# Layer two of a spline graph network: diagonal features by one VectorE product, and products with one operand in PSUM

## The chip, the cores and the metric

One core of a Trainium2 chip. The metric is the device time of one execution in microseconds. The program is one launch; all work is in single precision except for some one-hot matrices in bf16.

## What is computed

A graph of 3125 nodes (32 features each) and 100000 edges with three attributes. Three spline convolutions run over the same edges; the last has attributes moved by a per-node vector that comes from the second layer.

```python
def spline_basis(pseudo):            # KS = 5, D = 3, K = 125, S = 8
    pos = pseudo * (KS - 1)
    i0 = jnp.clip(jnp.floor(pos), 0, KS - 2).astype(jnp.int32)
    frac = pos - i0
    basis = jnp.prod(jnp.where(combos[None] == 1, frac[:, None, :], 1.0 - frac[:, None, :]), axis=-1)
    idx = jnp.sum((i0[:, None, :] + combos[None]) * strides[None, None, :], axis=-1)
    return (basis, idx)

def spline_conv(x, row, col, basis, idx, W, b):
    z = jnp.einsum('ni,kio->nko', x, W).reshape(N * K, Fout)
    gathered = z[col[:, None] * K + idx]
    msg = jnp.einsum('es,eso->eo', basis, gathered)
    out = jax.ops.segment_sum(msg, row, num_segments=N)
    deg = jax.ops.segment_sum(jnp.ones_like(msg[:, 0]), row, num_segments=N)
    return out / jnp.maximum(deg, 1.0)[:, None] + b

h = jax.nn.elu(spline_conv(ones, row, col, basis, idx, stn1_w, stn1_b))   # 1 -> 64
h = jax.nn.elu(spline_conv(h, row, col, basis, idx, stn2_w, stn2_b))      # 64 -> 64
h = jax.nn.elu(h @ stn3_w + stn3_b)
t = h @ stn4_w + stn4_b
new_pseudo = jnp.clip(pseudo + t[col] - t[row], 0.0, 1.0)
y = spline_conv(x, row, col, *spline_basis(new_pseudo), conv_w, conv_b)   # 32 -> 32
out = layernorm(x + y)
```

## The kernel before

**Placing the edges** (`place_edges`, up to about 1170 us) writes a record of every edge (three attributes, number of its source, target and so on) to a slot: nodes lie in 25 blocks of 128, each node has 32 slots, and edges beyond the 32nd of a node go to "mini" tiles of 16 groups of 8. It is not touched.

**Layer one** (`first_layer`, L592). The feature is 1, so a sum of basis values per node suffices. VectorE makes the hat functions of the three attributes in `make` (L716), which calls `ramps` (L565): four `tensor_scalar` operations give knees, one `scalar_tensor_tensor` (STT, L575) takes their differences for all three attributes, one more (L579) scales the first by the record's ROW word. Then `cross` (L724) multiplies attribute 0 by attribute 1 into `hat01` (product L728). GpSimd multiplies the third attribute by a mask of the node's place (L832, `hat2`). TensorE adds both up over the edges (`add`, L864), ScalarE copies the sums (L955), TensorE multiplies by weights (`weigh`, L873) and transposes (`turn`, L882). After the mini tiles comes a loop of 12 passes over pairs of blocks. In each pass VectorE also spreads one earlier batch of surplus sums (`spread_piece`, L752: `ov_hot` L755, `ov_hi` L756, `ov_spread` L758), and TensorE adds it (L890).

**Layer two** (`conv`, L1092). A block has 32 tiles of 128 edges, in 8 units of 4 tiles. Per unit:

- GpSimd gathers the features of the sources from DRAM, one indirect DMA per tile (L1514), four parts of 8 tiles per block, into `feat`, which holds two blocks. Its list of indices is a cast (L1508). Mini tiles have gathers of their own (L1528, cast L1522), 8 per pair of blocks. A pass of the loop is a pair: a first block with 8 minis, 72 gathers in all with the second.
- VectorE makes the 125 basis values of every edge (`cross`, L1197: `hat01` by the third attribute, 128x500).
- ScalarE sets the features apart by node (`set_apart`, L1300): four copies of 32 partitions x 256 (L1314) put each quarter of the partitions into its own columns of `apart`, whose other places were cleared at the start (L1184). It also copies 32 other words of each feature row (`x_part`, L1305) that SyncE stores for layer three.
- TensorE multiplies basis by `apart` (L1404) into `agg_ps`, ScalarE copies that to `agg` (L1320).

`basis`, `apart` and `agg_ps` have two buffers each. After the 8 units of a block TensorE multiplies `agg` by the weights (`weigh`, L1422, 128 matmuls) and transposes (`turn`, L1430), both with a copy by ScalarE behind. Mini tiles (`mini`, L1222 on VectorE, product L1230 by `of_half`) have a weights pass of their own (`weigh_o`); what they give is spread by VectorE in `spread_out` (L1233: `hot_o`, `hi_o`, product L1240) and added in four steps (L1460, L1244). `prepare` (L1202) makes the hats of the next block. The order of units (u) and minis (r) is written out:

```python
    FIRST = [("u", 0), ("u", 1), ("r", 0), ("r", 1), ("u", 2), ("u", 3), ("r", 2), ("r", 3), ("u", 4), ("u", 5),
             ("r", 4), ("r", 5), ("r", 6), ("r", 7), ("u", 6), ("u", 7)]
```

The block 24 (`LONE`) is done ahead of the loop of 12 pairs. Each engine runs its own list in order, and semaphores tie them. GpSimd's `take` (L1503) waits until the features of the block before last have been set apart and copied; `take_minis` (L1518) waits for ScalarE's copy of the mini features (`x_mini`, L1339), which stands at the end of ScalarE's `first`, behind the units 6 and 7.

**Layer three** (`last_conv`) works on other tiles, with gathers of its own (L1765). It is not touched.

## Time and profile before

| | us |
|---|---|
| median of 3 runs | 3310.06 (3305.13 to 3311.7) |
| the profiled execution | 3308.2 |
| its span (first to last instruction) | 3306.2 |
| GpSimd busy | 2153.5 (65%) |
| TensorE busy (matmul) | 2048.0 (62%) |
| VectorE busy | 1510.3 (46%) |
| ScalarE busy | 1459.5 (44%) |
| granted TensorE clock, mean | 0.808 |

The span runs from the first to the last instruction; the execution's time has 2.0 us around it. In the profile PE is TensorE's matmul, PEld its weight load, DVE VectorE, ACT ScalarE, POOL GpSimd, SP SyncE; L1404 is a line of the kernel. "Idle before" is the idle time of an engine ahead of an instruction, with an arrow to what ended it; "issue" means that nothing that the profile shows was waited for. A busy time of an indirect DMA is what GpSimd spends on issuing it, not the transfer.

### The profile page before, as it was taken

How to read it: one execution, taken by the hardware profiler on the slowest of the kernel's cores; microseconds unless marked ns; L12 is line 12 of the kernel's file. 1: busy time of each engine (PE TensorE's matmuls, PEld its weight loads, DVE VectorE, ACT ScalarE, POOL GpSimd, SP SyncE). 2: the span in 40 equal slices, each digit the busy share in tenths (PEclk: the TensorE clock that was granted, in tenths of full speed). 3: DMA queues.
4: the chain of work that ended last, by engine and by line, in shares of the span. 5: the costliest groups of instructions: out<-in, count | busy, mean ns of one | idle time of the engine just before them, and what ended most of it. 6: DMA issues, size and time to landing. Idle time of an engine off the chain costs nothing. (4 is left out here: it accounts for less than half of the span.)

```text
span 3306.2 us, 71785 instructions
## 1 busy us (share of the span) xinstructions
PE 2048.0 (62%) x24791; PEld 1670.2 (51%) x24791; DVE 1510.3 (46%) x4300; ACT 1459.5 (44%) x2603; POOL 2153.5 (65%) x2136
## 2 busy tenths in 40 slices
PE   3364445435444037467777777777777747889886
PEld 2363344434434024245555555555555536777775
DVE  9864345444434129522232223223222237777775
ACT  6243233223223033245555545555554625666664
POOL 0077777777777734267777777777777515777772
PEclk9966666566666558688999989898999968999998
DMA  2000000000000020122222222222222112222221
GB/s 93 1 3 3 3 3 3 3 3 3 3 3 3 3 48 0 35 44 46 53 52 51 47 52 51 47 52 51 52 47 52 46 14 28 29 28 30 30 28 20
DMA packets 217219, 95.89 MB, mean 29 GB/s; under 512 B 194306, under 2 KB 197736, under 8 KB 216804
## 3 DMA queue, kind: packets, MB, share of 16 engines
q0 software_dynamic: 63904, 47.85, 8.5%
q1 hardware_dynamic: 152892, 42.98, 5.7%
q8 instruction: 143, 2.34, 0.3%
q10 hardware_dynamic: 260, 2.56, 0.2%
q14 instruction: 20, 0.16, 0.0%
HBM read 68.62 MB, written 25.00 MB: 28 GB/s over the span
## 5 line engine op out<-in xcount | busy, mean ns | idle before, releaser
L537 POOL DMA_INDIRECT slots<-record,slot_i x784 | 761.6, 971 | 403.7 <-issue 246.9
L1514 POOL DMA_INDIRECT feattwo<-table,index x800 | 809.0, 1011 | 257.8 <-issue 237.8
L1404 PE MATMUL agg_pstwo<-aparttwo,basistwo 128*125 128x256 f32 x1600 | 455.1, 439 | 233.5 <-ACT aparttwo L1314 191.1
L1404 PEld LDWEIGHTS agg_pstwo<-aparttwo,basistwo 128*125 128x125 f32 x1600 | 335.9, 218 | 348.8 <-issue 290.7
L407 PE MATMUL row_bc<-ident,col_row 128*128 128x128 f32 x791 | 157.3, 361 | 454.9 <-ACT col_lo_b L379 453.5
L1765 POOL DMA_INDIRECT t_far<-t_nodes,t_index x296 | 358.2, 1210 | 90.2 <-issue 90.2
L407 PEld LDWEIGHTS row_bc<-ident,col_row 128*128 128x128 f32 x791 | 130.6, 195 | 460.4 <-issue 460.0
L1197 DVE TENSOR_TENSOR basistwo<-hat01two,uptwo 128x500 f32<-128x500 f32 x200 | 133.9, 680 | 483.7 <-PE agg_pstwo L1404 482.0
L378 ACT COPY col_row<-row 128x7 f32 (+1 forms) x113 | 22.3, 197 | 698.8 <-DVE junk L470 651.9
L1314 ACT COPY aparttwo<-feattwo 32x256 f32<-32x256 f32 x800 | 321.0, 401 | 9.6
L1422 PE MATMUL rows_pstwo<-aggtwo,wttwo 125*64 125x64 f32 x9728 | 292.1, 222 | 42.0 <-ACT aggtwo L1320 26.4
L1422 PEld LDWEIGHTS rows_pstwo<-aggtwo,wttwo 125*64 125x64 f32 x9728 | 288.0, 138 | 59.7 <-issue 59.7
L420 PE MATMUL lookup<-places,hot_t 128*128 128x50 f32 x1568 | 253.6, 327 | 41.7 <-ACT hot_t L395 41.7
L1320 ACT COPY aggtwo<-agg_pstwo 125x1024 f32<-125x1024 f32 x200 | 202.4, 1012 | 171.1 <-PE agg_pstwo L1404 167.7
L420 PEld LDWEIGHTS lookup<-places,hot_t 128*128 128x128 f32 x1568 | 243.9, 244 | 50.1 <-issue 48.2
L2127 PE MATMUL agg_ps<-apart,basis 128*125 128x128 f32 x1600 | 216.6, 293 | 51.2 <-DVE basis L1876 51.0
L2127 PEld LDWEIGHTS agg_ps<-apart,basis 128*125 128x125 f32 x1600 | 200.0, 203 | 55.2 <-issue 54.0
L470 DVE SCALAR_TENSOR_TENSOR junk<-row_bc,col_row,lower 128x128 bf16<-128x128 f32 x784 | 220.9, 345 | 0.0
L1414 PE MATMUL agg_pstwo<-apart_otwo,basis_otwo 64*125 64x512 f32 x416 | 125.9, 700 | 71.5 <-ACT aggtwo L1320 69.0
L521 DVE TENSOR_TENSOR slot_i<-part,near 128x28 int32<-128x28 f32 x28 | 5.3, 188 | 346.1 <-SPq L546 346.0
L2003 ACT COPY agg<-agg_ps 125x1024 f32<-125x1024 f32 x100 | 101.1, 1011 | 125.6 <-PE agg_ps L2127 125.0
L1528 POOL DMA_INDIRECT feat_otwo<-table,index_o x104 | 105.0, 1010 | 38.0 <-issue 27.7
(317 smaller groups left out, 3455.4 us busy)
## 6 DMA issues: line engine op xcount, KB each, us to landing
feattwo<-table,index POOLq DMA_INDIRECT x800, 2.5
x_slots<-x_part SPq DMA_DIRECT2D x25, 512.0 KB, 2.7
apart<-x_slots SPq DMA_DIRECT2D x400, 32.0 KB
slots<-record,slot_i POOLq DMA_INDIRECT x784, 2.1
slots<-zeros SPq DMA_DIRECT2D x1, 5544.0 KB, 21.9
t_far<-t_nodes,t_index POOLq DMA_INDIRECT x296
apart_o<-x_slots SPq DMA_DIRECT2D x208, 8.0 KB
rec<-slots SPq DMA_DIRECT2D x12, 224.0 KB, 2.5
```

The source lines that it names most:

```text
L407: nc.tensor.transpose(row_bc[:, u, j, 0:EP], col_row[:, u, j:j + 1].to_broadcast([EP, P]), ident[:EP, :EP])
L420: last = nc.tensor.matmul(lookup[:EP, u, j * 2 * NT:(j + 1) * 2 * NT], hot_t[:, u, j, 0:EP], places[:, u, j].rearrange("p w h -> p (w h)") ...
L470: last = nc.vector.scalar_tensor_tensor(out=junk[:, j, 0:EP], in0=row_bc[:EP, v, j, 0:EP], scalar=col_row[:, v, j:j + 1], in1=lower[:EP, 0 ...
L537: pool.indirect_dma_start(slots, bass.IndirectOffsetOnAxis(ap=slot_i[:, u, j:j + 1], axis=0), record[:, u, j, :], None).then_inc(sent[u], 16)
L1197: return nc.vector.tensor_tensor(to.rearrange("p t (a b) -> p t a b", b=KS), hat01[:, ts, :].unsqueeze(3).to_broadcast([P, tiles, KS * KS, ...
L1314: last = nc.scalar.copy(apart[k, i % 2, :, q, :], feat[k, h.feat, i * UT:(i + 1) * UT, 0:F])
L1320: nc.scalar.copy(agg[:, :, h.second, :].rearrange("p f (q t) -> p f q t", q=NQ)[:, :, :, i * UT:(i + 1) * UT], agg_ps[:K, (i if h.second e ...
L1404: last = nc.tensor.matmul(agg_ps[:K, at, j * NQ * F:(j + 1) * NQ * F], basis[:, i % 2, j, :], apart[:, i % 2, j].rearrange("p q f -> p (q ...
L1422: last = nc.tensor.matmul(to[u * F:(u + 1) * F, :], wt[:, f * F:(f + 1) * F], agg[:, f, of, u * H:(u + 1) * H], start=(f == 0), stop=(f == ...
L1514: pool.indirect_dma_start(feat[:, h.feat, j, :], None, table, bass.IndirectOffsetOnAxis(ap=index[:, h.feat, j:j + 1], axis=0)).then_inc(ca ...
L1765: pool.indirect_dma_start(t_far[:, j, :], None, t_nodes, bass.IndirectOffsetOnAxis(ap=t_index[:, j:j + 1], axis=0)).then_inc(t_came, 16)
L2127: last = nc.tensor.matmul(agg_ps[:K, at % 2, j * NQ * F:(j + 1) * NQ * F], basis[:, i % R, j, :], apart[:, i % R, j].rearrange("p q f -> p ...
```

## The change

In layer two the features are set apart by VectorE: one product of the gathered features (4 tiles x 64, repeated for 4 groups) with a 128x4 mask in PSUM, 128x1024 per unit, behind the unit's basis product. ScalarE keeps the copies of `agg_ps`, `x_part` and the rest; `x_mini` moves ahead of `rows_o`. The second and third attribute's hats, the masks and `hi_o` lie in PSUM, so that VectorE's products L1197, L1230, L1240 and `hat01` take one operand from there. For that one bank is needed; `turned` shares a bank with `rows` now, and TensorE's waits for copies out of this bank stand ahead of `weigh` instead of `turn`. In layer one, too, the second attribute's hats and `ov_hi` are in PSUM, `turned` and the mini sums share `row_ps`, and the STT of three attributes becomes three of one each.

```diff
@@ first_layer
-        hat = sb("hat1", [P, 2 * TPB, D, KS], F32, c)
+        hat_in = sb("hat1", [P, 2 * TPB, 2, KS], F32, c)
...
-        turned_bank = ps("turned_ps1", [P, 512], F32, c)
+        turned_bank = row_ps[:, P:512]
+        factors = ps("factors1", [P, 512], F32, c)
+        hat_mid = factors[:, 0:2 * TPB * KS].rearrange("p (t k) -> p t k", k=KS)
+        hi = factors[:, 2 * TPB * KS:2 * TPB * KS + 2 * NT].rearrange("p (v t) -> p v t", v=2)
...
+                for d, to in ((1, hat_mid[:, ts, :]), (2, hat_in[:, ts, 1, :]), (0, hat_in[:, ts, 0, :])):
+                    t = ch.did(nc.vector.scalar_tensor_tensor(out=to, in0=knee[:, ts, d, 0:KS], scalar=1.0, in1=knee[:, ts, d, 1:KS + 1],
+                                                              op0=ALU.add, op1=ALU.subtract))
...
-                                        hat[:, ts, 0, :].unsqueeze(3).to_broadcast([P, tiles, KS, KS]),
-                                        hat[:, ts, 1, :].unsqueeze(2).to_broadcast([P, tiles, KS, KS]),
+                                        hat_in[:, ts, 0, :].unsqueeze(3).to_broadcast([P, tiles, KS, KS]),
+                                        hat_mid[:, ts, :].unsqueeze(2).to_broadcast([P, tiles, KS, KS]),
...
             def weigh(c, w, of, us):
                 hold(pe, sums_copied, c + 3, held["pe"])
+                hold(pe, turned_copied, w + 1, held["pe"])
...
             def turn(w, us):
                 hold(pe, rows_copied, w + 1, held["pe"])
-                hold(pe, turned_copied, w + 1, held["pe"])
@@ conv
-        turned_bank = ps("turned_ps" + name, [P, 512], F32, c)
+        factors = ps("factors" + name, [P, 512], F32, c)
...
+        turned_bank = rows_bank[:, 2 * H:2 * H + 3 * F]
...
+        PT = (TPB + OT) * KS
+        up1, up2 = [factors[:, n * PT:(n + 1) * PT].rearrange("p (t k) -> p t k", k=KS) for n in range(2)]
+        half_ps, hi_ps = factors[:, 2 * PT:2 * PT + NH], factors[:, 2 * PT + NH:2 * PT + NH + NT]
+        block_ps = factors[:, 2 * PT + NH + NT:2 * PT + NH + NT + NQ]
@@ conv, VectorE
-            nc.vector.memset(apart[:, :, :, :, :], 0.0).then_inc(apart_clear, 1)
+            dve.sem_inc(apart_ready, NU)
+            ch.did(nc.vector.tensor_copy(block_ps, of_block[:, :]))
...
+                for d, to in enumerate((up0, up1, up2)):
+                    t = ch.did(nc.vector.scalar_tensor_tensor(out=to[:, ts, :], in0=knee[:, ts, d, 0:KS], scalar=1.0,
+                                                              in1=knee[:, ts, d, 1:KS + 1], op0=ALU.add, op1=ALU.subtract))
...
-                                               up[:, ts, 2, :].unsqueeze(2).to_broadcast([P, tiles, KS * KS, KS]),
+                                               up2[:, ts, :].unsqueeze(2).to_broadcast([P, tiles, KS * KS, KS]),
...
                 cross(basis[:, i % 2], slice(i * UT, (i + 1) * UT), UT).then_inc(basis_ready, 1)
+                if i % UP == 0:
+                    dve.wait_ge(came[h.feat][i // UP], h.seen * (16 * TPB // PARTS))
+                nc.vector.tensor_tensor(apart[:, i % 2], feat[:, h.feat, i * UT:(i + 1) * UT, 0:F].unsqueeze(2).to_broadcast([P, UT, NQ, F]),
+                                        block_ps.unsqueeze(1).unsqueeze(3).to_broadcast([P, UT, NQ, F]), ALU.mult).then_inc(apart_ready, 1)
...
-                                        of_half[:, :].unsqueeze(2).to_broadcast([P, NH, F]),
+                                        half_ps.unsqueeze(2).to_broadcast([P, NH, F]),
...
-                                        hi_o[:, :].unsqueeze(2).to_broadcast([P, NT, F]), ALU.mult).then_inc(o_spread, 1)
+                                        hi_ps.unsqueeze(2).to_broadcast([P, NT, F]), ALU.mult).then_inc(o_spread, 1)
@@ conv, ScalarE
-                for q in range(NQ):
-                    k = slice(q * Q, (q + 1) * Q)
-                    last = nc.scalar.copy(apart[k, i % 2, :, q, :], feat[k, h.feat, i * UT:(i + 1) * UT, 0:F])
-                last.then_inc(apart_ready, 1)
...
-                set_apart(h, 0)
                 for kind, i in FIRST:
                     if kind == "u":
-                        if i + 1 < NU:
-                            set_apart(h, i + 1)
                         take(h, i)
+                        if i % UP == 0:
+                            take_x(h, i // UP)
                     else:
                         take_mini(h, i)
                         if i == OT - 1:
+                            x_mini(h)
                             rows_o(h)
-                x_mini(h)
                 turned_o(h)
                 rows(h)
@@ conv, TensorE
+            def weigh_o(r, copied):
 
                 hold(pe, agg_copied, r.mini(OT - 1) + 3, held["pe"])
+                hold(pe, blocks_copied, copied, held["pe"])
...
             def rows(h):
 
                 hold(pe, agg_copied, h.user(NU - 1) + 3, held["pe"])
-                weigh(rows_ps, h.second).then_inc(rows_ready, 1)
-                hold(pe, rows_copied, h.turn + 1, held["pe"])
                 if h.second:
                     hold(pe, blocks_copied, h.turn + 1, held["pe"])
                 else:
                     hold(pe, o_turned_copied, h.round + 1, held["pe"])
+                weigh(rows_ps, h.second).then_inc(rows_ready, 1)
+                hold(pe, rows_copied, h.turn + 1, held["pe"])
                 turn(turned_ps[h.second], rows_t).then_inc(turned, 1)
```

## Rows read from the trace of the kernel before

**Rows 1.** Busy time by stretch: us, then PE, PEld, DVE, ACT, POOL; clock, DMA.

```profile
1240.00:1363.00 123.00, 90.82 (x1967) 54.43 (x1965) 103.28 (x140) 50.26 (x126) 47.91 (x25) 0.86 0.00 0
...
1391.00:2627.00 1236.00, 897.35 (x11692) 669.29 (x11692) 351.77 (x738) 661.72 (x1267) 926.07 (x941) 0.91 0.22 51
...
2662.00:3306.00 644.00, 516.85 (x6505) 441.15 (x6505) 438.53 (x676) 359.53 (x467) 392.63 (x353) 0.88 0.21 26
```

**Rows 2.** Waits, whole span: waiter, what ended the wait, us in total, times, longest.

```profile
POOL feattwo L1514 <- issue: 237.8, 775, 0.9
...
PE agg_pstwo L1404 <- ACT aparttwo L1314: 191.1, 108, 38.0
```

**Rows 3.** Groups of layer two: count, busy us, mean ns, idle before.

```profile
L1514 POOL DMA_INDIRECT feattwo<-table,index x800 | 809.0, 1011 | 257.8 <-issue 237.8 <-POOL index L1508 19.9
L1404 PE MATMUL agg_pstwo<-aparttwo,basistwo 128*125 128x256 f32 x1600 | 455.1, 439 | 233.5 <-ACT aparttwo L1314 191.1 <-DVE basistwo L1197 29.7 <-issue 12.8
...
L1314 ACT COPY aparttwo<-feattwo 32x256 f32<-32x256 f32 x800 | 321.0, 401 | 9.6
...
L1197 DVE TENSOR_TENSOR basistwo<-hat01two,uptwo 128x500 f32<-128x500 f32 x200 | 133.9, 680 | 483.7 <-PE agg_pstwo L1404 482.0
...
L1528 POOL DMA_INDIRECT feat_otwo<-table,index_o x104 | 105.0, 1010 | 38.0 <-issue 27.7 <-POOL index_o L1522 10.3
...
L1230 DVE TENSOR_TENSOR apart_otwo<-feat_otwo,of_half 128x512 f32<-128x512 f32 x104 | 71.3, 686 | 0.0
...
L1508 POOL CAST index<-rec 128x32 int32 x24 | 7.2, 298 | 0.1
```

**Rows 4.** Line L1514: ns min/median/max, first and last start; page: us to landing.

```profile
L1514 POOL DMA_INDIRECT feattwo<-table,index x800: 940/945/2300, 1391.1 to 2626.1; - x160
...
feattwo<-table,index POOLq DMA_INDIRECT x800, 2.5
```

**Rows 5.** Timeline, VectorE and GpSimd, layer two and three: start us, duration us.

```profile
2122.34 1.83 DVE L1240 TENSOR_TENSOR hid<-turned_ottwo,hi_otwo 128x1600 f32<-128x1600 f32 x1 [0.68 <-ACT turned_ottwo L1337]
...
2122.69 2.30 POOL L1514 DMA_INDIRECT feattwo<-table,index  x1 [0.30 <-issue]
...
2868.16 0.78 DVE L1826 TENSOR_TENSOR masked<-got,hi_mask 128x600 f32<-128x600 f32 x1 [1.49 <-issue]
...
2868.77 0.95 POOL L1765 DMA_INDIRECT t_far<-t_nodes,t_index  x1 [0.30 <-issue]
```

**Rows 6.** Timeline of GpSimd: index casts of the second block, two successive pairs.

```profile
1610.99 0.24 POOL L1508 CAST index<-rec 128x32 int32 x1
...
1707.93 0.25 POOL L1508 CAST index<-rec 128x32 int32 x1
```

**Rows 7.** Timeline at the start of layer two, ScalarE and GpSimd.

```profile
1454.65 1.01 ACT L1326 COPY aggtwo<-agg_pstwo 125x1024 f32<-125x1024 f32 x1 [0.58 <-PE agg_pstwo L1414]
...
1469.71 1.61 POOL L1522 CAST index_o<-rec 128x8 int32 x1 [14.81 <-ACT x_part_o L1344]
```

**Rows 8.** Timeline at the end of layer two: last weights pass.

```profile
2646.36 7.68 PE L1422 MATMUL rows_pstwo<-aggtwo,wttwo 125*64 125x64 f32 x256 [1.19 <-ACT aggtwo L1320]
```

**Rows 9.** Groups of VectorE by shape, whole span.

```profile
L1244 DVE TENSOR_TENSOR extra<-extra,add_pstwo 128x512 f32<-128x512 f32 x39 | 26.8, 687 | 200.9 <-PE add_pstwo L1460 200.9
```

**Rows 10.** Timeline of layer one's pair loop.

```profile
1281.37 3.84 POOL L832 TENSOR_TENSOR hat<-hat,of_block 128x640 f32<-128x640 f32 x2 [5.21 <-DVEq L722]
...
1284.01 1.35 DVE L755 TENSOR_TENSOR ov_hot<-iota,ov_lo 128x128 f32<-128x128 f32 x1
...
1290.42 3.83 POOL L832 TENSOR_TENSOR hat<-hat,of_block 128x640 f32<-128x640 f32 x2 [5.22 <-DVEq L722]
...
1296.60 1.96 PE L890 MATMUL add_ps<-ov_spread,ov_hot 128*128 128x512 f32 x4 [0.83 <-DVE ov_spread L758]
...
1353.33 1.93 POOL L832 TENSOR_TENSOR hat<-hat,of_block 128x640 f32<-128x640 f32 x1 [4.12 <-DVEq L722]
```

**Rows 11.** Groups of layer three: the gather.

```profile
L1765 POOL DMA_INDIRECT t_far<-t_nodes,t_index x296 | 358.2, 1210 | 90.2 <-issue 90.2
```

More of the change, by code:

```diff
@@ L781, in _ @@
             spread_piece(ch, OB - 1, 1, s_spread_last)
-            start, per = ch.n, HATS + 1
+            start, per = ch.n, HATS + 3
             with dve.Fori(0, PAIRS) as it:
@@ L906, in _ @@
                     add(2 * w + 2, 0, OT, NM)
+                if w == 0:
+                    hold(pe, mini_taken, 1, held["pe"])
                 weigh(2 * w + 1, w, sums_o, both)
@@ L1089, in _, with conv @@
                 sp.wait_ge(s_out, 32)
-def conv(nc, sb, ps, sem, held, rec, of_half, iota, ident, rounds, blocks, extra, hid, ov_lo, ov_hi, weights, table, x_slots):
+def conv(nc, sb, ps, sem, held, rec, of_block, of_half, iota, ident, rounds, blocks, extra, hid, ov_lo, ov_hi, weights, table, x_slots):
     name, F = "two", FH
@@ L1211, in prepare @@
                     parts.append(from_rec(far, bass.ds(h.o * OT + BASE, OT)))
-                ch.need(ramps(ch, parts, knee, up))
-                ch.need(hat_pairs(ch, slice(0, TPB if h.second else TPB + OT), up, hat01))
+                ch.need(ramps_out(ch, parts))
+                ch.need(pairs_out(ch, slice(0, TPB if h.second else TPB + OT)))
             def unit(h, i):
@@ L1257, in _ @@
             spread_out(ch, LONE)
-            start, per = ch.n, 12 + 7 + 1
+            start, per = ch.n, 12 + 7 + 1 + 4
             with dve.Fori(0, PAIRS) as it:
@@ L1290, in _ @@
             act.sem_inc(agg_copied, 2)
-            act.sem_inc(apart_ready, NU)
             act.sem_inc(x_ready, 1)
@@ L1491, in over_round @@
                     mini(r, j)
-                weigh_o(r)
-                turn_o(r, NT + 1)
+                weigh_o(r, NT + 1)
+                turn_o(r)
                 add(r)
```

93 lines of the change are left out of this document (54 added, 39 removed).

## The prediction

> **What bounds the kernel now.** I read the busy time by stage first. Layer two takes 1236 of the 3306.2 us of the profiled execution, layer one's pair loop 123, layer three 644 [rows 1]; the change touches the first two only. In layer two the average shares point at nobody: GpSimd 75%, TensorE 73%, ScalarE 54%, VectorE 28% [rows 1]. So the waits come next. TensorE waits 191.1 us for the feature copies of ScalarE (L1314), which reads like the bottleneck [rows 2]. But GpSimd, which issues the gathers, waits for nobody between them: what stands ahead of 775 of 800 gathers is "issue", 0.3 us each [rows 2]. An engine that waits for no one while the others wait now and then is the bound, and TensorE's 191.1 us is then mostly slack. GpSimd's chain of 904 gathers sets the length of layer two, with two exceptions: one real stall at its start, and the tail behind the last gather.
>
> Next, how long a gather must take. The median is 945 ns and the minimum 940, but the mean is 1011 [rows 3, 4]: a few are stretched, up to 2300. Laid beside VectorE in time, the cause shows. VectorE starts the 128x1600 product (both operands in SBUF) at 2122.34 and needs 1.83 us, to 2124.17; the gather issued at 2122.69 takes 2.30, that is 1.35 more than the median, and ends about 0.95 after VectorE is done [rows 5]. So a gather that starts while such a product runs waits for its end. The counter-example is in layer three: the gather of 2868.77 starts inside the product `masked`, 2868.16 to 2868.94, which has one operand in PSUM, and takes 0.95 [rows 5]. That is what the change turns on.
>
> **The change, part by part.**
>
> 1. Gathers freed of VectorE. Excess over the median now: 800 x (1011 - 945) = 52.8 us, 104 x (1010 - 945) = 6.8; the index casts, 24 x (298 - 240) = 1.4, where 240 is an undisturbed one, and some 2 in the `index_o` casts, most of it the one of 1.61 us [rows 3, 4, 6, 7]. Together 63 us, all on the bounding chain. After the change L1197, L1230, L1240, L587 and the new product have one operand in PSUM. What remains with two SBUF operands or in short back-to-back runs is the knee work of `prepare`, the scaling by ROW and the two comparisons of `spread_out`. Their weight: the expected delay from a product of length d goes with d squared, so the 1.83, the 0.68s and the 0.69s carry it [rows 3, 5] and the remaining short pieces about a tenth (an estimate: this trace shows none longer than 0.8 us). I keep 6 us: gain 57 us. Check by period: the pair of index casts at 1610.99 and 1707.93 is 96.94 apart [rows 6]; 72 gathers x (0.945 + 0.30) + 3 casts x 1.05 = 92.7, a difference of 4.2 per pair, 52 over 12.5 pairs. Bounds: 0 (the port isn't the reason, or another engine becomes the bound at today's pace) and 63.
>
> 2. The stall at the start of layer two. At 1469.71 GpSimd's cast of `index_o` had waited 14.81 us for ScalarE's `x_part_o` copy [rows 7]. ScalarE did that copy behind the 7.7 us of `weigh_o`, behind units 6 and 7; the copy of the last mini batch had ended at 1455.66 [rows 7]. The change puts `x_mini` right behind it, ahead of `rows_o`. GpSimd would then go on at about 1456.1, against 1454.9 when it began to wait. In addition ScalarE no longer stops at the feature copy of unit 6, whose data come last, ahead of the mini batches, so these too are earlier. Gain 13.6 to 14.8, taken 14.8.
>
> 3. The tail. The last gather starts at 2626.1 and ends at 2627.0, the weights pass of the last half starts at 2646.36: 19.4 us [rows 4, 8], because ScalarE runs 1.64 us of copies (4 x 401 ns) and a 1.0 us copy per unit and is several units behind. After the change: landing 2.5 us after the issue [rows 4], feature product of unit 6 (a 1024-wide one lies between the 687 ns of 512 wide and the 1.83 us of 1600 wide; on that line 1.22 [rows 5, 9]), basis and features of unit 7 0.7 + 1.2, TensorE 455.1 / 200 = 2.3 [rows 3], ScalarE's copy 1.0 [rows 7], hops 0.4: 9.3. Gain 10. If VectorE carried a backlog of four units (1.9 each), gain 2.
>
> 4. ScalarE loses 800 x 401 ns = 321 us [rows 3], VectorE gets 200 x 1.22 = 244 us. Neither is on GpSimd's chain, so this is worth nothing by itself as long as the consumers keep pace. Do they? GpSimd will give them a pair every 92.9 us. TensorE's work is 897.35 us over 1236, 70.4 per 96.9 us pair [rows 1]; its three weights passes of 7.7 us are in it. VectorE's is 351.77 over 1236, 27.6 per pair [rows 1], and 16 x 1.22 = 19.5 come to it: 47. A unit costs ScalarE 1.6 + 1.0 now; it will cost VectorE 1.9 and TensorE 2.3, side by side with two buffers. In VectorE's queue the feature product's new wait for a part of the gathers stands ahead of the next `prepare` and of `spread_out`; both are needed only behind a 7.7 us weights pass, and wait there. The holds that the shared PSUM bank adds (TensorE's `weigh` behind the last copy out of the bank) cost about 0.3 us per pair, in that slack. Clearing `apart` goes from VectorE's start, off the chain.
>
> 5. The price of a PSUM operand. `extra`, 128x512 with one operand in PSUM, takes 687 ns; `apart_o`, 128x512 from SBUF alone, 686 [rows 3, 9]. I take zero. The Trainium skill, VectorE: DVE Perf Modes, section on the TRN2 errata, speaks against the change here: it puts a PSUM source at 120 fixed cycles against 58 for SBUF, an estimate of 65 ns more per product, 49 products a pair, 3 us of VectorE's time a pair. It would still be hidden beside GpSimd. The trace does not agree: 1 ns.
>
> 6. Layer one. The pair loop has a period of 9.05 us (1281.37 to 1290.42) [rows 10]. There GpSimd computes too: two products of 640 take 3.84 us, because each waits for VectorE's `hat01` product and VectorE's for it; VectorE's small `ov_hot` then takes 1.35 us, until GpSimd is through [rows 10]. The single product at 1353.33 took 1.93, 0.8 of it beside VectorE's [rows 10]: alone it needs about 1.13. So GpSimd's two will take 2.3 to 2.5 instead of 3.84, `ov_hot` (still two SBUF operands) ends 1.4 earlier, and one STT split in three costs 0.15 more: 1.25 per pair, 12 pairs, 15 us. TensorE, which now waits 0.83 us for the spread [rows 10], has the addition, the weights and the second addition between two spreads, and falls behind in part at its lower clock; 13 us taken, bounds 5 and 16. The start of layer one (mini batches) is held by ScalarE and TensorE: 0 to 1.
>
> Sum: 57 + 14.8 + 10 + 13 = 95 us. The profiled execution took 3308.2 us with 2.0 around its span; the median of the runs is 3310.06, 1.9 above it. 3310 - 95 = 3215.
>
> **The rivals.**
>
> A. The consumers become the bound. VectorE must now do basis and features in one queue, and the features wait for gathers. For it: TensorE is busy 73% already and stops at each weights pass. Against: the sums of step 4, 47 and 70 of 93 us. If the pair stays at 96.9, only stall, tail and layer one remain, 14.8 + 10 + 13 = 38: 3272.
>
> B. Slower: the PSUM operand does not free the gathers. Then VectorE's load hurts them more. In layer three VectorE is busy 438.53 of 644 us [rows 1], and a gather takes 1210 ns on the mean there [rows 11], 265 over the median, against 66 over at 28% in layer two; with the new products VectorE is busy half of the time (47 of 93), which on that line is 175 ns, 110 more, 904 times: +99. The stall and tail give 25 back, layer one nothing: 3384. It decides from the point where a gather starting inside a one-operand product is delayed; the row of 2868.77 says no.
>
> C. The features leave ScalarE, but the gathers' stretch has more of its cause in what stays (the knee operations): half the stretch remains, 3215 + 26 = 3241. For it: such operations run back to back, up to nine in a row. Against: the worst gathers stand beside products [rows 5], none of the knee pieces is longer than 0.8 us. A sentence of the Trainium skill would make this the whole of it: SBUF — State Buffer, "Who interferes with whom", infers that a `tensor_tensor` takes only the read side of the pair shared with GpSimd while the writing of descriptors needs the write side. By that no product would stretch a gather, step 1 would be worth nothing, and the sum would be 3272; the trace does not agree, as the gather of 2122.69 shows.
>
> **Chances.** Forecast 78% (its own range 3200 to 3232), C 9%, A 8%, B 3%, the rest (layer one and two both better, down to 3195) 2%. Range 3198 to 3252. What measurement can tell from no change is 0.2%, 6.6 us. Faster 0.94, same 0.02, slower 0.04.
>
> **What would show it.** Right: the mean gather of layer two at 945 to 955 ns, its maximum under 1.5 us; no wait of `index_o` above 2 us; index casts of successive pairs 93 us apart; last gather to last weights pass under 11 us; GpSimd's product in layer one near 1.15 us, period 7.7 to 8; layer three unchanged at 644. Wrong: a GpSimd wait on `apart_ready` or `x_ready` inside the loop (A), gathers stretched beside the 1024-wide product (B), or beside the knee operations (C).

## The result

The changed kernel takes 3211.57 us (median of 4, 3209.69 to 3212.31), the kernel before 3310.22 beside it on the same chip: the ratio is 0.9704, 95% interval 0.9687 to 0.9721. The profiled execution has a span of 3209.9 us, against 3306.2 before. 3215 was forecast.

The stages of the changed kernel, in the table that [rows 1] shows of before (stretch in us, then busy time and instructions of TensorE, its weight loads, VectorE, ScalarE and GpSimd, the granted clock of TensorE, DMA share, GB/s): the pair loop of layer one in part, the gathers of layer two, the tail behind the last one, layer three.

```profile
1240.00:1350.00 110.00, 85.33 (x1967) 51.99 (x1966) 87.61 (x166) 50.44 (x126) 31.34 (x25) 0.92 0.00 0
1377.00:2538.00 1161.00, 890.37 (x11724) 679.52 (x11724) 573.48 (x987) 354.10 (x488) 864.22 (x941) 0.91 0.24 54
2538.00:2566.00 28.00, 14.71 (x276) 12.77 (x276) 5.29 (x5) 2.75 (x5) 0.00 (x0) 0.76 0.06 21
2566.00:3210.00 644.00, 520.10 (x6505) 441.64 (x6505) 435.80 (x675) 359.33 (x467) 390.93 (x353) 0.88 0.21 26
```

VectorE has taken over what ScalarE gave up (now 49% and 30% of the stretch), and the stretch of the gathers is shorter. The last row is cut to the 644 us of [rows 1], so its length says nothing; its busy times are within 4 us of those before. The groups behind it, to be laid beside [rows 3] (name and count, busy us and mean ns of one, idle time before them and who ended it):

```profile
L1550 POOL DMA_INDIRECT feattwo<-table,index x800 | 757.4, 947 | 257.8 <-issue 237.9
L1440 PE MATMUL agg_pstwo<-aparttwo,basistwo 128*125 128x256 f32 x1600 | 449.7, 443 | 221.9 <-DVE aparttwo L1269 132.2
L1269 DVE TENSOR_TENSOR aparttwo<-feattwo,factorstwo 128x1024 f32<-128x1024 f32 x200 | 243.0, 1215 | 242.2 <-DMA feattwo<-table,index 242.2
L1564 POOL DMA_INDIRECT feat_otwo<-table,index_o x104 | 98.3, 945 | 38.0 <-issue 27.7
```

A gather takes 947 ns on the mean instead of 1011, and 945 instead of 1010 on the mini tiles. The new product waits 242 us for gathers, and TensorE waits 132 us for that product: the chain in front of TensorE now stands behind GpSimd. The line of the gathers over the whole trace (minimum, median and maximum in ns, first and last start), against [rows 4]:

```profile
L1550 POOL DMA_INDIRECT feattwo<-table,index x800: 940/944/1113, 1377.2 to 2535.5; - x160
```

The longest gather is 1113 ns where one took 2300. From the first to the end of the last it is 1159.2 us, against 1235.9: 76.7 gained. The start came 13.9 us earlier from layer one. From the last gather to the node stage it is 27.2 us (2563.61 - 2536.46), against 35.4 (2662.37 - 2627.0): 8.2. From there to the end 2.5 us were lost (646.3 against 643.8). No edit touches that part, and in the profiled executions of the experiments it lies between 639.6 and 651.5, so 2.5 is scatter. Sum: 96.3 us, the difference of the spans.

The tail of the changed kernel, in order of time (start, duration, engine, line, what; in brackets the idle time before it and its releaser):

```profile
2535.52 0.94 POOL L1550 DMA_INDIRECT feattwo<-table,index  x1 [0.30 <-issue]
2538.01 1.22 DVE L1269 TENSOR_TENSOR aparttwo<-feattwo,factorstwo 128x1024 f32<-128x1024 f32 x1 [4.50 <-DMA feattwo<-table,index]
2539.62 6.69 PE L1440 MATMUL agg_pstwo<-aparttwo,basistwo 128*125 128x256 f32 x16 [5.01 <-DVE aparttwo L1269]
2547.75 7.68 PE L1458 MATMUL rows_pstwo<-aggtwo,wttwo 125*64 125x64 f32 x256 [1.44 <-ACT aggtwo L1358]
```

The feature rows were there 1.6 us after the last gather ended, and the last weights pass starts 11.3 us after it, where [rows 4, 8] had 19.4.

Layer one's pair loop, two successive passes:

```profile
1286.08 2.50 POOL L846 TENSOR_TENSOR hat<-hat,of_block 128x640 f32<-128x640 f32 x2 [5.36 <-DVEq L736]
1288.16 0.57 DVE L769 TENSOR_TENSOR ov_hot<-iota,ov_lo 128x128 f32<-128x128 f32 x1 [0.45 <-PE add_ps L904]
1293.93 2.51 POOL L846 TENSOR_TENSOR hat<-hat,of_block 128x640 f32<-128x640 f32 x2 [5.35 <-DVEq L736]
```

The period is 7.85 us instead of 9.05 [rows 10]. The two products of GpSimd take 2.50 us instead of 3.84. `ov_hot` takes 0.57 instead of 1.35, and VectorE now waits 0.45 us ahead of it for TensorE's addition.

### The profile page after: what moved, and what is told of

Read it like the earlier page. It is cut to its first block and busy times, and to the rows that moved or that the text cites. A ratio compares the mean times of both kernels' runs of the same rounds, so it can differ in the third digit from the quotient of the medians.

```text
span 3209.9 us, 71020 instructions
## 1 busy us (share of the span) xinstructions
PE 2043.3 (64%) x24791; PEld 1686.7 (53%) x24791; DVE 1712.6 (53%) x4581; ACT 1140.9 (36%) x1803; POOL 2071.8 (65%) x2136
## 5 line engine op out<-in xcount | busy, mean ns | idle before, releaser
L1550 POOL DMA_INDIRECT feattwo<-table,index x800 | 757.4, 947 | 257.8 <-issue 237.9
L1440 PEld LDWEIGHTS agg_pstwo<-aparttwo,basistwo 128*125 128x125 f32 x1600 | 346.1, 223 | 321.6 <-issue 256.8
L1269 DVE TENSOR_TENSOR aparttwo<-feattwo,factorstwo 128x1024 f32<-128x1024 f32 x200 | 243.0, 1215 | 242.2 <-DMA feattwo<-table,index 242.2
L420 PE MATMUL lookup<-places,hot_t 128*128 128x50 f32 x1568 | 263.6, 336 | 35.7 <-ACT hot_t L395 35.5
L420 PEld LDWEIGHTS lookup<-places,hot_t 128*128 128x128 f32 x1568 | 254.1, 252 | 43.5 <-issue 41.5
L1242 DVE TENSOR_TENSOR basistwo<-hat01two,factorstwo 128x500 f32<-128x500 f32 x200 | 134.2, 671 | 170.6 <-PE agg_pstwo L1440 168.6
L2039 ACT COPY agg<-agg_ps 125x1024 f32<-125x1024 f32 x100 | 101.1, 1011 | 124.0 <-PE agg_ps L2163 123.3
L479 DVE TENSOR_TENSOR masked<-lookup,hi_mask 128x350 f32<-128x350 f32 x112 | 58.6, 523 | 148.6 <-PE lookup L420 145.3
L1564 POOL DMA_INDIRECT feat_otwo<-table,index_o x104 | 98.3, 945 | 38.0 <-issue 27.7
```

Source lines behind the costliest of these rows:

```text
L420: last = nc.tensor.matmul(lookup[:EP, u, j * 2 * NT:(j + 1) * 2 * NT], hot_t[:, u, j, 0:EP], places[:, u, j].rearrange("p w h -> p (w h)") ...
L1242: return nc.vector.tensor_tensor(to.rearrange("p t (a b) -> p t a b", b=KS), hat01[:, ts, :].unsqueeze(3).to_broadcast([P, tiles, KS * KS, ...
L1269: nc.vector.tensor_tensor(apart[:, i % 2], feat[:, h.feat, i * UT:(i + 1) * UT, 0:F].unsqueeze(2).to_broadcast([P, UT, NQ, F]), block_ps.u ...
L1440: last = nc.tensor.matmul(agg_ps[:K, at, j * NQ * F:(j + 1) * NQ * F], basis[:, i % 2, j, :], apart[:, i % 2, j].rearrange("p q f -> p (q ...
L1550: pool.indirect_dma_start(feat[:, h.feat, j, :], None, table, bass.IndirectOffsetOnAxis(ap=index[:, h.feat, j:j + 1], axis=0)).then_inc(ca ...
```

## The experiments

All runs are compared by their ratio to the kernel before, which ran beside them on the same chip, since its median was not the same each time (3305.65 to 3310.22). "Against the changed kernel" is the difference of a ratio and 0.9704, times 3310; each is good to some 7 to 10 us. The theories A to F named in the expectations belong to the experiments; where a rival of the prediction is meant, the text says so.

| Run | Median us | Ratio (95%) | Against the changed kernel, us |
|---|---|---|---|
| e1_mask_sbuf | 3286.95 | 0.9936 (0.9912 to 0.9960) | +77 |
| e3_up2_sbuf | 3237.57 | 0.9795 (0.9779 to 0.9812) | +30 |
| e2_all_sbuf | 3325.89 | 1.0056 (1.0039 to 1.0073) | +117 |
| e4_features_scalar | 3258.17 | 0.9856 (0.9839 to 0.9872) | +50 |
| e7_two_copies | 3222.99 | 0.9744 (0.9728 to 0.9761) | +13 |
| e8b_scalar_half_gathers | 3253.34 | 0.9826 (0.9801 to 0.9850) | +40 |
| e8_after_half_gathers | 3094.66 | 0.9362 (0.9347 to 0.9378) | -113 |
| e10_warm | 3282.71 | 0.9922 (0.9905 to 0.9939) | +72 |
| e12_operands_alone | 3276.60 | 0.9902 (0.9885 to 0.9920) | +66 |
| e6_x_mini_late | 3211.34 | 0.9705 (0.9693 to 0.9718) | 0 |
| e5_layer1_before | 3222.20 | 0.9746 (0.9733 to 0.9758) | +14 |
| e11_casts_vector | 3174.95 | 0.9599 (0.9586 to 0.9611) | -35 |

### Does the second SBUF operand hold the gathers?

**e1_mask_sbuf**: the new product reads its mask from SBUF.

```diff
-    block_ps.unsqueeze(1).unsqueeze(3).to_broadcast([P, UT, NQ, F]), ALU.mult).then_inc(apart_ready, 1)
+    of_block[:, :].unsqueeze(1).unsqueeze(3).to_broadcast([P, UT, NQ, F]), ALU.mult).then_inc(apart_ready, 1)
```

> The changed kernel with one edit: the mask of the 200 diagonal-feature products of layer two is read from its SBUF copy, so these products (1.215 us each) have two SBUF operands again. Theory A (a gather that starts beside a two-SBUF-operand product is held until the product ends): a start falls into a product with its length over the gather's period of 1.245 us, and waits half the length on the mean, so 200 x 1.215 x 1.215 / 2 / 1.245 = 119 us; the same sum over the products of the kernel before gives 74 where 63 were measured, so about +100 us, 3310 us, gathers' mean about 1.06 us with some of 2 us and more. Theory B (a slowdown in proportion to the products' busy time, 63 us per some 260 us before): 243 x 0.24 = +59 us, 3270. Rival C (the operands don't matter, the stretch came from something else that the change moved): 3212, mean 947 ns.

**e3_up2_sbuf**: the third hat factor in SBUF, which makes 304 basis products read SBUF alone.

```diff
-        up1, up2 = [factors[:, n * PT:(n + 1) * PT].rearrange("p (t k) -> p t k", k=KS) for n in range(2)]
+        up1 = factors[:, 0:PT].rearrange("p (t k) -> p t k", k=KS)
+        up2 = sb("up2" + name, [P, PT // KS, KS], F32, c)
```

> The changed kernel with one edit: the third hat factor (the second operand of the 200 basis products of 0.67 us and of the 104 small ones) stands in SBUF again. Theory A (held until the product ends): 200 x 0.67 x 0.67 / 2 / 1.245 = 36, times 63/74 gives +31 us, 3242. Theory B (in proportion to busy time): 156 x 0.24 = +37 us, 3249. Rival C (operands don't matter): 3212. With the run on the mask, A and B differ in the ratio of the two losses: 3.3 to 1 by A, 1.6 to 1 by B.

**e2_all_sbuf**: e1's edit, and the buffer of all factors moved.

```diff
-        factors = ps("factors" + name, [P, 512], F32, c)
+        factors = sb("factors" + name, [P, 512], F32, c)
```

> The changed kernel with all the PSUM operands of layer two put back into SBUF: what is left is the move of the diagonal features from ScalarE to VectorE, the earlier x copy and the new first layer. Theory A: 3212 + 63 + 100 = 3375 us, slower than the kernel before. Theory B: 3212 + 63 + 59 = 3334, slower too. Rival C (the move is what frees the gathers): 3212.

The groups of the gathers, first of e1, then of e3 (with its basis products), then of e2:

```profile
L1550 POOL DMA_INDIRECT feattwo<-table,index x800 | 829.1, 1036 | 257.8 <-issue 237.9 <-POOL index L1544 19.9
L1564 POOL DMA_INDIRECT feat_otwo<-table,index_o x104 | 107.1, 1030 | 38.0 <-issue 27.7 <-POOL index_o L1558 10.3
```

```profile
L1551 POOL DMA_INDIRECT feattwo<-table,index x800 | 783.5, 979 | 257.8 <-issue 237.9 <-POOL index L1545 19.9
L1565 POOL DMA_INDIRECT feat_otwo<-table,index_o x104 | 104.2, 1002 | 38.0 <-issue 27.7 <-POOL index_o L1559 10.3
L1243 DVE TENSOR_TENSOR basistwo<-hat01two,up2two 128x500 f32<-128x500 f32 x200 | 135.5, 677 | 158.2 <-PE agg_pstwo L1441 156.3
```

```profile
L1550 POOL DMA_INDIRECT feattwo<-table,index x800 | 858.9, 1074 | 257.8 <-issue 237.9 <-POOL index L1544 19.9
L1564 POOL DMA_INDIRECT feat_otwo<-table,index_o x104 | 113.1, 1087 | 38.0 <-issue 27.7 <-POOL index_o L1558 10.3
```

The gathers' sums grow by 80.5, 32.0 and 116.3 us over the changed kernel's 855.7, and the runs by 77, 30 and 117: within the scatter the loss is the gathers' stretch. C falls, and with it rival B of the prediction, that the PSUM operand frees nothing. Single gathers beside the mask product of e1 show the rule:

```profile
2150.92 1.22 DVE L1269 TENSOR_TENSOR aparttwo<-feattwo,of_block 128x1024 f32<-128x1024 f32 x1
2151.02 1.93 POOL L1550 DMA_INDIRECT feattwo<-table,index  x1 [0.30 <-issue]
2153.26 0.94 POOL L1550 DMA_INDIRECT feattwo<-table,index  x1 [0.30 <-issue]
2153.33 1.22 DVE L1269 TENSOR_TENSOR aparttwo<-feattwo,of_block 128x1024 f32<-128x1024 f32 x1
2165.01 1.22 DVE L1269 TENSOR_TENSOR aparttwo<-feattwo,of_block 128x1024 f32<-128x1024 f32 x1
2165.74 1.31 POOL L1564 DMA_INDIRECT feat_otwo<-table,index_o  x1 [0.30 <-issue]
```

In the changed kernel, with the mask in PSUM, a gather that starts at the same place of the same product is not stretched:

```profile
2138.19 1.22 DVE L1269 TENSOR_TENSOR aparttwo<-feattwo,factorstwo 128x1024 f32<-128x1024 f32 x1 [1.95 <-DMA feattwo<-table,index]
2138.29 0.94 POOL L1550 DMA_INDIRECT feattwo<-table,index  x1 [0.30 <-issue]
```

The gather of 2151.02 starts inside a product and ends 0.81 us after the product's end (2152.14). The one of 2165.74 starts late in another and ends 0.82 us after its end. The one of 2153.26 starts 0.07 us ahead of a product and is untouched. These are not picked cases. In e1's trace 176 gathers of layer two start inside a mask product with more than 0.13 us of it left: 170 of them end 0.80 to 0.84 us after the product, and the other 6 started in its first 0.04 us and take the usual 0.94. In the changed kernel 172 start so, and none is held. It is the start of a gather that is held, for the rest of the product, as A says.

The sizes were less well told. A gave 100, 31 and (e2) 163 us, B 59, 37 and 122; the runs gave 77, 30 and 117. By the sizes alone B, a slowdown in proportion to busy time, does better in e2; it is the single gathers that decide against it. A's sum has two faults. It leaves out that a held gather needs only 0.81 us from the product's end, 0.13 less than a whole one: with that, 200 x (1.215 - 0.13)^2 / (2 x 1.245) gives 95 us for e1 and the same sum 23 us for e3, without the factor 63/74. And it assumes that a start falls anywhere in a product, but the products are released by gathers that land, so their phase is not random. Whether that is the rest of the difference (80.5 and 32.0 by the groups) was not tested.

The same hold is left in layer three, which no edit touches. There 120 of the 296 gathers of the changed kernel are held, and these make up all of their 79 us above 945 ns:

```profile
L1801 POOL DMA_INDIRECT t_far<-t_nodes,t_index x296 | 359.2, 1213 | 90.2 <-issue 90.2
```

What layer three would gain from products with one PSUM operand was not tested; GpSimd is busy for 61% of that stretch, so the 79 us need not all lie on its chain.

The Trainium skill, SBUF — State Buffer, section "Who interferes with whom", infers that a `tensor_tensor` doesn't stall the writing of descriptors. The gathers here are stretched by it all the same: one operand of one product, moved from PSUM to SBUF, is 80 us of gather time. Which part of a gather's work is held, the writing of descriptors or the reading of its index, no run here tells.

### What is the move from ScalarE worth?

**e4_features_scalar**: all of the changed kernel, but ScalarE sets the features apart again.

```diff
-                nc.vector.tensor_tensor(apart[:, i % 2], feat[:, h.feat, i * UT:(i + 1) * UT, 0:F].unsqueeze(2).to_broadcast([P, UT, NQ, F]),
-                                        block_ps.unsqueeze(1).unsqueeze(3).to_broadcast([P, UT, NQ, F]), ALU.mult).then_inc(apart_ready, 1)
+                for q in range(NQ):
+                    k = slice(q * Q, (q + 1) * Q)
+                    last = nc.scalar.copy(apart[k, i % 2, :, q, :], feat[k, h.feat, i * UT:(i + 1) * UT, 0:F])
+                last.then_inc(apart_ready, 1)
```

> The changed kernel with the diagonal features copied by ScalarE again (four copies of 32 partitions a unit, into a zeroed buffer) and no mask product; the PSUM operands, the earlier x copy and the first layer stay. My step says that the move is worth nothing by itself, as both engines lie far below the gather chain: 3212 us within 4, gathers' mean 947 ns. Rival: the move gives a share of the gain (the copies of ScalarE, 321 ns each, stretch gathers or delay the units): 3225 or more.

(A single copy of ScalarE is 401 ns; 321 is the sum of all 800 in us.) The run lost 50 us with clean gathers. Groups of e4 over layer two:

```profile
L1559 POOL DMA_INDIRECT feattwo<-table,index x800 | 756.9, 946 | 257.8 <-issue 237.6 <-POOL index L1553 19.9 <-ACT aparttwo L1359 0.3
L1449 PE MATMUL agg_pstwo<-aparttwo,basistwo 128*125 128x256 f32 x1600 | 457.5, 441 | 219.5 <-ACT aparttwo L1359 120.1 <-issue 70.4 <-DVE basistwo L1242 29.0
```

TensorE waits 120 us for ScalarE's copies. Before the change it waited 191.1 [rows 2], and I had called that slack. In e4 the last gather and the node stage stand so:

```profile
2551.17 0.94 POOL L1559 DMA_INDIRECT feattwo<-table,index  x1 [0.30 <-issue]
2614.02 1.82 DVE L1021 TENSOR_TENSOR node_two<-blocks,extra 128x1600 f32<-128x1600 f32 x1 [22.28 <-PEq L1126]
```

Between them lie 61.9 us, 27.2 in the changed kernel. GpSimd runs ahead, the consumers are a good half block behind at the end, and GpSimd waits 12.9 us in four places for a buffer of features to be set apart, most of the 15.6 us by which the last gather ends later. Three runs were made to tell why.

**e7_two_copies**:

```diff
-                for q in range(NQ):
+                for q in range(2):
```

> The kernel with the features on ScalarE again and all else as in the changed one, of which ScalarE copies two of the four partition blocks of a unit instead of four (the other two stay zero: that part of the sum is left out). With four copies the loss was 46.6 us, the gathers' mean stayed at 946 ns, the copies and the eviction took ScalarE 4 x 0.401 + 1.01 = 2.6 us a unit against 1.96 us on TensorE. Theory D (ScalarE's in-order queue binds the consumers in the stretches of units, a pair of halves takes 95.8 us there): two copies make it 1.8 us a unit, below TensorE's, the gather chain binds again: 3212 to 3220. Rival E (the loss comes from where the copies stand in the order, behind the waits for the rows, whatever they last): 3245 or more.

**e8b_scalar_half_gathers** and **e8_after_half_gathers**: e4 and the changed kernel with every second large gather left out (the buffer is cleared once before, which puts the first gather at 1385 us instead of 1377).

```diff
-                for j in range(p * TPB // PARTS, (p + 1) * TPB // PARTS):
+                for j in range(p * TPB // PARTS, (p + 1) * TPB // PARTS, 2):
```

> Features on ScalarE with four copies, all else as in the changed kernel, and only every second of the 800 large gathers issued (half of the feature rows stay zero; that part is left out). Theory D: the consumers set the pace at 95.8 us a pair, so taking about 40 us a pair off the gather chain changes almost nothing: 3258 less some 10 us of the start, about 3245. Rival F (the gather chain still binds through the moments at which buffers come free): below 3220.

> The changed kernel with only every second of the 800 large gathers issued (half of the feature rows stay zero; that part is left out). Theory: in the changed kernel the gather chain binds at 92.3 us a pair, and the consumers with the features on VectorE have a limit of their own below it, some 80 us by TensorE's 70 us of work and its waits for the shared banks: 12.5 pairs x 12 = 150 us less, about 3060. Rival: the consumers are as slow as with ScalarE's copies (95.8 us a pair): 3212 or more.

The copy of the minis' rows by ScalarE occurs once a pair, so two of them give the consumers' own period. First e8b, then e8, five and six pairs apart:

```profile
1683.94 0.21 ACT L1379 COPY rows_ottwo<-rows_pstwo 128x64 f32<-128x64 f32 x1 [7.77 <-PE rows_pstwo L1469]
2161.18 0.21 ACT L1379 COPY rows_ottwo<-rows_pstwo 128x64 f32<-128x64 f32 x1 [7.77 <-PE rows_pstwo L1469]
```

```profile
1648.63 0.21 ACT L1372 COPY rows_ottwo<-rows_pstwo 128x64 f32<-128x64 f32 x1 [7.89 <-PE rows_pstwo L1460]
2143.51 0.21 ACT L1372 COPY rows_ottwo<-rows_pstwo 128x64 f32<-128x64 f32 x1 [7.89 <-PE rows_pstwo L1460]
```

95.4 us a pair with the features on ScalarE, 82.5 with them on VectorE. By the same copy the kernel before needed 97.7 (1628.22 to 2116.51 is five pairs) and the changed one 92.7 (1670.33 to 2133.66). So before the change the gathers bound, and some 2 us a pair behind them the consumers (over all eleven periods the means are 97.1 for the kernel before and 95.5 for e8b). With half of the gathers gone e8b lies 10 us below e4, e8 113 us below the changed kernel (150 was expected; the limit is 82.5, not 80). With half of the copies (e7) 37 of the 50 us return; of the 13 left 8 lie ahead of the node stage, at the upper edge of what D expected, and 5 in the untouched part behind it. D holds, E and F fall.

One thing in the 95.4 is not the kernel before's: e8b has the shared bank of `rows` and `turned`, so its weights pass waits for copies out of it. The waits ahead of the weights passes (1391 to 2660 us) in the kernel before, and in a kernel with the shared bank and ScalarE's features (e12, below):

```profile
L1422 PE MATMUL rows_pstwo<-aggtwo,wttwo 125*64 125x64 f32 x9728 | 292.1, 222 | 42.0 <-ACT aggtwo L1320 26.4 <-ACT aggtwo L1326 15.6
L1453 PE MATMUL rows_pstwo<-aggtwo,wttwo 125*64 125x64 f32 x9728 | 293.6, 223 | 55.0 <-ACT turned_ottwo L1368 19.1 <-ACT aggtwo L1357 18.6 <-ACT aggtwo L1351 17.2
```

These are 13 us more, of which 4 come back ahead of the transposes: 9 us, or 0.7 a pair, where step 4 took 0.3. The limit of the kernel before itself may be lower than 95.4 by about that much; no run has ScalarE's features with separate banks and clean gathers. By the traces the consumers' limit is a sum over stretches: while units run, ScalarE's 2.6 us a unit sets the pace and TensorE waits; while a weights pass runs, 7.7 us, TensorE sets it and ScalarE waits, since only two buffers lie between them.

**e12_operands_alone**: the kernel before with layer two's second operands in PSUM and what that brings along (the shared bank with its waits, and three STTs for one); nothing else.

> The kernel before (first layer, features on ScalarE, the late x copy) with only layer two's second operands in PSUM. The prediction on record has the operands alone worth 57 us in the gathers, and the move from ScalarE nothing: about 3250. Theory D (with clean gathers the consumers with ScalarE's copies bind, at 95.8 us a pair against 96.9 before): 3258 for the run with the features on ScalarE, plus 14 for the first layer, plus 0 to 15 for the late x copy: 3272 to 3287, a gain of 20 to 35 us.

The gain was 32 us (ratio 0.9902). Its last gather and node stage:

```profile
2571.07 0.94 POOL L1545 DMA_INDIRECT feattwo<-table,index  x1 [0.30 <-issue]
2633.72 1.83 DVE L1007 TENSOR_TENSOR node_two<-blocks,extra 128x1600 f32<-128x1600 f32 x1 [22.53 <-PEq L1112]
```

The last gather ends at 2572.0 instead of 2627.0, 55 us earlier, near the 57 of step 1. The tail behind it is 61.7 us instead of 35.4, and gives 26 of them back. This is where the gain of the operands goes if ScalarE keeps the features. The result lies in the 20 to 35 us that D gave; how much of the 26 is the shared bank's, and not ScalarE's, was not separated.

### The other parts

**e6_x_mini_late**: ScalarE's order of before.

```diff
                         if i == OT - 1:
-                            x_mini(h)
                             rows_o(h)
+                x_mini(h)
                 turned_o(h)
```

> The changed kernel with ScalarE's copy of the small units' x part standing after the last units again, as before. The step on record: the wait of GpSimd for this copy, 14.8 us once at the start of layer two, comes back, +14 us, 3226. Rival: the faster consumers make the copy early enough anyway: 3212.

Nothing was lost: the rival was right, and the 14 us of the step on record did not come. GpSimd's wait for that copy in e6 (us in total, times, longest):

```profile
POOL index_o L1558 <- ACT x_part_o L1382: 2.8, 1, 2.8
```

In e4, which has the early copy but ScalarE's features, it is 2.1 us.
Each of the two edits removes nearly all of the 14.8 us; with both no such wait is left.

**e5_layer1_before**: the first layer of the kernel before in the changed one.

> The changed kernel with the first layer of the kernel before (all its operands in SBUF). By the two traces the first layer ends 13.9 us later and nothing behind it changes: 3226. Rival: part of the 13.9 us comes back later: less than +8.

+14 us, as expected.

**e10_warm**: TensorE at work ahead of the last two units of every second block.

```diff
                 for i in range(2, NU):
+                    if i == NU - 2:
+                        hold(pe, blocks_copied, b.turn + 1, held["pe"])
+                        for f in range(2 * F):
+                            for u in range(2):
+                                nc.tensor.matmul(rows_ps[u * F:(u + 1) * F, :], wt[:, f % F * F:(f % F + 1) * F], wt[:, 0:H], start=True, stop=True)
                     unit(b, i)
```

> The changed kernel with 128 matmuls of 64 columns on constants before the seventh unit of every second half, into rows that the weights pass overwrites: TensorE works in the 5.0 us in which it otherwise waits for the last gathers. The last two units took 6.69 us after that wait at a granted clock of 0.76 in that window, where the kernel before had 1.96 us a unit. Theory (the wait lowered the clock): the last two units take 3.9 us, last gather to last weights pass 8.5 us instead of 11.3, in all 3 us less, 3209, at the edge of what can be measured. Rival (the 6.69 us come from something else, such as the banks): unchanged, and the added work may cost up to 1 us a pair, 3212 to 3225.

The filler was mis-sized: the edit issues 2 x 64 x 2 = 256 matmuls, not the 128 of the expectation, twice the weights pass of [rows 8] (128 matmuls, x256 there). They take 15 us, not 5. The last filler and the units behind it:

```profile
2596.67 15.15 PE L1524 MATMUL rows_pstwo<-wttwo 125*64 125x64 f32 x512
2611.78 3.69 PE L1440 MATMUL agg_pstwo<-aparttwo,basistwo 128*125 128x256 f32 x16
```

15.15 us more a pair on TensorE bring the consumers from 82.5 to 97.5 us (five pairs from 1686.58 to 2174.32), 4.8 above the gathers' pace: over 12 pairs that is 58 of the 72 us lost. That the filler adds up with the 82.5 like this is a check on it. What the run was made for shows too. The two units took 3.69 us right behind the work, and 6.69 after a wait of 5.01. Inside the changed kernel the same 16 matmuls differ by what stood ahead of them:

```profile
2156.91 5.21 PE L1440 MATMUL agg_pstwo<-aparttwo,basistwo 128*125 128x256 f32 x16 [2.79 <-DVE aparttwo L1269]
2162.63 3.69 PE L1440 MATMUL agg_pstwo<-aparttwo,basistwo 128*125 128x256 f32 x16 [0.51 <-DVE aparttwo L1269]
```

The granted clock of these stretches settles what did it (1.00 is 2.4 GHz, 0.50 the lower level of 1.2). First the changed kernel's 6.69, 5.21 and 3.69 us, then the 3.69 us of e10 behind the filler:

```profile
2539.60:2546.40 6.80, 6.69 (x16) 4.96 (x16) 1.35 (x2) 1.37 (x3) 0.00 (x0) 0.55 0.09 37
2156.90:2162.20 5.30, 5.21 (x16) 3.96 (x16) 3.10 (x5) 1.36 (x3) 3.97 (x5) 0.71 0.19 40
2162.60:2166.40 3.80, 3.69 (x16) 2.83 (x16) 2.04 (x3) 1.93 (x4) 2.88 (x4) 1.00 0.17 40
```

```profile
2611.80:2615.50 3.70, 3.67 (x18) 2.88 (x16) 0.00 (x0) 1.32 (x2) 0.00 (x0) 1.00 0.00 0
```

Time and clock multiply to 3.7 each time, so the rival (banks or something else) falls: the two units run at 0.55 behind the wait of 5.01 us, nearly the lower level. A filler of the right size was not run, so what it would give back of the 3 us net is open.

**e11_casts_vector**: a version to beat both. GpSimd's index casts stand on the bound of layer two. In the changed kernel:

```profile
2084.31 0.94 POOL L1550 DMA_INDIRECT feattwo<-table,index  x1 [0.30 <-issue]
2085.25 0.20 POOL L1558 CAST index_o<-rec 128x8 int32 x1
2086.24 0.95 POOL L1564 DMA_INDIRECT feat_otwo<-table,index_o  x1 [0.79 <-POOL index_o L1558]
```

Between the end of a gather and the next start lie 0.99 us with a cast and 0.30 without. VectorE makes the casts as soon as a buffer's gathers are over, half a pair ahead:

```diff
+            def cast(block, feat):
+                nc.vector.tensor_copy(index[:, feat, :], rec[:, bass.ds(block * TPB, TPB), COL]).then_inc(index_ready, 1)
...
                 first(a)
+                cast(it * 2 + 2, 0)
+                cast_o(it + 1)
                 prepare(b)
...
-                nc.gpsimd.tensor_copy(index[:, h.feat, :], rec[:, bass.ds(h.block * TPB, TPB), COL]).then_inc(index_ready, 1)
                 hold(pool, index_ready, h.turn + 1, held["pool"])
```

> A version meant to beat both: the changed kernel with the casts of the gather indices on VectorE, into the same buffers, as soon as the gathers that read them are over; GpSimd issues gathers alone. In the trace of the changed kernel a cast puts 0.99 to 1.04 us between two gathers instead of 0.30, 38 times: 27 us. The consumers' own limit was 83 us a pair with half of the gathers left out, below the 90 that remain, so it should all be gained: 3185. Rival (the first gather after any semaphore wait starts 0.8 us late, cast or not): 3205.

3174.95 us, 35 us below the changed kernel and 4.0% below the one before. GpSimd's waits between 1377 and 2500 us are then the 0.30 us between two gathers, here those of the large ones (the same line of the minis says 104 times):

```profile
POOL feattwo L1565 <- issue: 241.7, 793, 0.3
```

The stretch from first to last gather is 1132.8 us instead of 1159.2: 26.4, the 27 expected. The first gather came 6.6 us earlier (1370.6 instead of 1377.2); but the node stage of layer one, ahead of every edit, was already 6.3 us ahead, and so was the placing of the edges at 1100 us (6.7). So some 6 of the 35 us are not shown to be the casts'. Why that part was shorter is open; in seven other runs with the new first layer the first gather starts between 1376.8 and 1378.4.

## Why the prediction held, point by point

- **Step 1, the gathers.** The mechanism is shown (e1, e2, e3, single gathers). Of the 63 us of stretch 2 are left, not 6. The time from the first gather to the last shrank by 76.7 us where steps 1 and 2 said 71.8. Two readings were weaker than they sounded. The held gather of 2122.69 ends 0.82 us after the product, not 0.95. And by that rule the counter-example of 2868.77, which starts 0.17 us before its product ends, would have taken 0.99 us if it had been held, against 0.95 seen: it hardly decides anything. The same trace has a row that does, a gather with 0.81 us of a one-PSUM-operand product ahead of it, which would have taken 1.63 if held:

```profile
3185.57 0.99 DVE L1909 TENSOR_TENSOR extra<-extra,got 128x800 f32<-128x800 f32 x1 [1.38 <-PE got L2182]
3185.75 0.94 POOL L1765 DMA_INDIRECT t_far<-t_nodes,t_index  x1 [0.30 <-issue]
```

- **Step 2, the stall.** The 14.8 us went, but the gain was put down to the earlier copy, with the freed ScalarE as an extra. e6 shows that the move of the features alone removes 12 of them.
- **Step 3, the tail.** 11.3 us instead of the 9.3 of the sum. TensorE's term was mis-sized: one unit of 2.3 us, the mean of the layer, behind VectorE, where both units ran on TensorE in a row, 3.35 us each at a granted clock of 0.55. The landing was 1.6 us, not 2.5. The sign "under 11 us" missed.
- **Step 4, the move from ScalarE.** This step failed. It said that the move is worth nothing by itself, as the copies aren't on GpSimd's chain and the consumers have 47 and 70 us of work in a pair of 93. That they keep pace in the new arrangement was right (82.5 us against 92.7). What it never asked is whether the old one could have kept up, since it read TensorE's 191.1 us of waits as slack. With ScalarE's copies the consumers have a limit of 95.4 us a pair (e8b), some 2 below the old pace of the gathers and above the new one. The operands alone gave 32 us (e12). The move with all operands in SBUF, even with the better first layer and the earlier copy, made the kernel slower than before (e2, ratio 1.0056), although the first layer alone is worth 14 us (e5). The whole change gave 98. So operands and move are worth 84 us together, 32 and less than nothing apart. In the sum the error cancelled, as the change made both.
- **Step 5, the price of a PSUM operand.** None: the basis product takes 671 ns with one and 677 with its factor in SBUF (e3), the mask product 1215 and 1224 (e1). The rule that the prediction cited from the Trainium skill, VectorE: DVE Perf Modes, on the TRN2 errata, would have it some 65 ns longer (an estimate from that page's cycles); these rows do not agree.
- **Step 6, layer one.** 13.9 us by the trace, 14 by e5; 13 was taken, with a period of 7.7 to 8. GpSimd's product alone takes 1.27 us (25 of them), not 1.13 to 1.15: of the 1.93 us of the single product from which it was taken 0.66 were delay by VectorE, not 0.8.
- **The rivals of the prediction.** A was nearer than its sums said. Its own form, VectorE with two jobs, did not come, but consumers that bind are what happens when only the operands change (e12), and there it is ScalarE. B is excluded by e1, C by a maximum of 1113 ns with all knee operations still there.
- **The sum.** 95 us were forecast and 96.3 found between the spans. The closeness is in part luck: steps 1 and 2 gave 5 us more than they said, layer one 1 more, the tail 2 less, and 2.5 went in the scatter behind the node stage. Of the signs that the prediction named, the mean gather (947), its maximum (1.11 us), the distance of the index casts (92.2 us), no wait of `index_o` above 2 us and layer one's period (7.85) came; the tail (11.3) and GpSimd's product (1.27) missed.

## What to carry to other kernels

A gather that GpSimd issues while VectorE works on two SBUF operands waits for the end of that operation. With the gathers as the bound, put the small, often read factor of long products into PSUM. Before crediting an edit on the bounding chain, measure the second chain by itself, by leaving out half of the first one's work: busy shares of 54% and 73% hid a chain only some 2 us of 97 behind, as two engines that feed each other through two buffers bound in turn. And look for small operations on the bounding engine: a cast of 0.2 us cost 0.7 (e11).

## What was not expected of the hardware

- A cast on GpSimd ahead of an indirect gather leaves 0.79 us until the gather starts, where gather follows gather by 0.30.
- A gather that starts just ahead of a two-SBUF-operand product (0.07 us), or in its first 0.04 us (6 in e1), is not touched by it; one that starts 0.10 us into it is held to its end and then takes 0.81 us, 0.13 less than an undisturbed one in full.
- The same 16 matmuls took 3.69, 5.21 and 6.69 us behind waits of 0.51, 2.79 and 5.01 us, at granted clocks of 1.00, 0.71 and 0.55.
